# Adding three biases on VectorE and GpSimd instead of on TensorE, in a fused linear-attention and mixture-of-experts layer

**Profile.** One profiled execution on the slowest core, in us unless ns is written; L12 is line 12 of the kernel. 1 busy time (PEld: TensorE's weight loads), 2 busy tenths in 40 slices (PEclk: granted clock), 3 DMA queues, 4 the chain that ended last, 5 costly groups with the idle time before them and its releaser, 6 DMA issues. The chain is left out here.

```text
span 686.8 us, 15289 instructions
## 1 busy us (share of the span) xinstructions
PE 554.4 (81%) x5108; PEld 498.4 (73%) x5108; DVE 406.0 (59%) x1306; ACT 366.8 (53%) x775; POOL 333.0 (48%) x375
## 2 busy tenths in 40 slices
PE   3868869788577986979787877797899789999970
PEld 3656758677466976878677877697787668999960
DVE  3555557565645775667565666577558835555540
ACT  3646664555436653665466555655374436545530
POOL 2043344731551646444754557255646764555532
PEclk9999799899879999989998999899899989999995
DMA  5112113101120322313141314131222332334332
GB/s 170 39 32 77 62 32 98 62 29 31 56 65 22 64 55 64 71 32 71 64 86 25 74 47 91 16 78 47 59 53 55 79 63 47 57 55 78 49 47 23
DMA packets 27195, 39.95 MB, mean 58 GB/s; under 512 B 3968, under 2 KB 20352, under 8 KB 27104
## 3 DMA queue, kind: packets, MB, share of 16 engines
q0 software_dynamic: 14784, 24.11, 18.0%
q1 hardware_dynamic: 12304, 14.72, 6.7%
q10 hardware_dynamic: 32, 0.13, 0.1%
HBM read 19.05 MB, written 20.04 MB: 57 GB/s over the span
## 5 line engine op out<-in xcount | busy, mean ns | idle before, releaser
L543 POOL DMA_INDIRECT out<-late,tok_of x63 | 101.5, 1612 | 79.7 <-DMA out<-late,tok_of 56.2
L1023 DVE TENSOR_TENSOR work<-ps,cst 128x512 f32<-128x512 f32 x128 | 81.8, 681 | 0.0
L940 ACT ACTIVATE late<-ps,w_of 128x256 f32<-128x256 f32 x63 | 29.8, 473 | 92.6 <-DMA out<-late,tok_of 48.2
L531 POOL DMA_INDIRECT late<-xs_rows,block_row x63 | 63.9, 1014 | 21.5 <-issue 18.5
L579 PE MATMUL ps<-q_eo,k_map 32*128 32x256 f32 x512 | 42.3, 450 | 37.7 <-DVE xbT_lo L1262 21.6
L519 POOL DMA_INDIRECT xs_rows<-rows,row_at x56 | 55.9, 999 | 31.7 <-DVE row_at L1154 18.4
L1266 DVE TENSOR_TENSOR hbT_lo<-ps,hbT_hi 128x256 fp32r<-128x256 f32 x63 | 26.8, 425 | 55.0 <-ACT hbT_hi L933 54.1
L579 PEld LDWEIGHTS ps<-q_eo,k_map 32*128 32x128 f32 x512 | 26.5, 207 | 44.0 <-issue 23.6
L1262 DVE TENSOR_TENSOR xbT_lo<-ps,xbT_hi 128x256 fp32r<-128x256 f32 x63 | 26.4, 420 | 46.1 <-ACT xbT_hi L922 45.9
L477 POOL TENSOR_TENSOR rstd<-var,minus_half 128x2 f32<-128x2 f32 x16 | 11.6, 723 | 83.5 <-DVE var L1002 83.5
L558 PE MATMUL ps<-dn_hi,hbT_hi 128*128 x126 | 37.9, 301 | 4.6 <-DVE hbT_lo L1266 4.5
(11 more groups left out here) (245 smaller groups left out, 2079.8 us busy)
## 6 DMA issues: line engine op xcount, KB each, us to landing
x_in<-in_x SPq DMA_DIRECT2D x16, 256.0 KB, 3.0
out<-x SPq DMA_DIRECT2D x16, 256.0 KB, 2.3
late<-in_w_up SPq DMA_DIRECT2D x9, 256.0 KB, 2.8
late<-in_w_down SPq DMA_DIRECT2D x9, 256.0 KB, 3.0
late<-in_w_att SPq DMA_DIRECT2D x4, 256.0 KB, 5.0
late<-xs_rows,block_row POOLq DMA_INDIRECT x63, 2.9
out<-late,tok_of POOLq DMA_INDIRECT x63, 3.8
xs_rows<-rows,row_at POOLq DMA_INDIRECT x56, 2.6
```

The source lines that it names most:

```text
L531: pool.indirect_dma_start(xs[k % XS_RING].bitcast(I32), None, xs_rows, bass.IndirectOffsetOnAxis(block_row[:, k:k + 1], 0)).then_inc(gathe ...
L543: pool.indirect_dma_start(out, bass.IndirectOffsetOnAxis(tok_of[:, k:k + 1].bitcast(U32), 0), y[k % Y_RING], None, compute_op=ALU.add).the ...
L940: act.activation(y[k % Y_RING], bank(p)[:, 0:D], ACT.Copy, scale=w_of[:, k:k + 1]).then_inc(freed(p), 1)
L1023: dve.tensor_tensor(work[:, k % 4, :, :], bank(a)[:, :].rearrange("p (j n) -> p j n", j=4), causal.unsqueeze(1).to_broadcast([P, 4, P]), A ...
```

**Old kernel.**

| what | value |
|---|---|
| time, median of 3 runs | 688.79 us (687.67 to 689.76) |
| time of the profiled execution | 688.63 us |
| span of the profiled execution | 686.8 us |
| PE busy (TensorE products) | 554.4 us, 81%, 5108 instructions |
| PEld busy (weight loads) | 498.4 us, 73% |
| DVE busy (VectorE) | 406.0 us, 59%, 1306 instructions |
| ACT busy (ScalarE) | 366.8 us, 53%, 775 instructions |
| POOL busy (GpSimd) | 333.0 us, 48%, 375 instructions |
| mean granted clock of TensorE, as a share of full speed | 0.922 |
| share of the span on the chain that ended last: PE, DMA, DVE | 14%, 5%, 4% |

**Reference program.**

```python
# attention, on layernorm(x): 16 heads of 16, causal linear attention
q = elu(xn @ Wq.T + bq) + 1;  k = elu(xn @ Wk.T + bk) + 1
v = xn @ Wv.T + bv
kv_cum, k_cum = cumsum(k (x) v), cumsum(k)          # over the tokens
out = (q . kv_cum) / max(q . k_cum, 1e-6)
x = x + (out @ Wo.T + bo)

# feed-forward, on xf = layernorm(x): one shared expert, 2 of 8 routed ones
shared = silu(xf @ sh_up_w + sh_up_b) @ sh_down_w + sh_down_b
topk_w, topk_i = top_k(softmax(xf @ gate_w.T), 2)   # then made to sum to one
y = sum over the chosen e of w_e * (silu(xf @ up_w[e] + up_b[e]) @ down_w[e] + down_b[e])
x = x + (y + shared)
```

**Modification.** The set-out rows for `bv`, `bo` and `sh_down_b` are dropped from `brow`, and the products with them at `V`, `OP` and `Y`. A new tensor `btok` holds the three rows on all 128 partitions, loaded by one DMA of 384 KB ahead of the load of the remaining bias rows. GpSimd adds `bo` to a unit of `x_in` after ScalarE has normalized it, and `sh_down_b` to a unit of `x2` after both its chunks have been normalized. V's eviction moves from ScalarE to VectorE, which adds `bv` as it evicts. Two small tiles now lie in the buffer `h`.

```diff
-        brow = sb("brow", [P, NE + 2, D], F32R)
+        brow = sb("brow", [P, NE, D], F32R)
+        btok = sb("btok", [P, 3, D])
...
+        brow_raw, brow_low = h[:, 0, :], h[:, 1, :]
...
-            sp.dma_start(brow_raw[:, :], b_rows).then_inc(bias_loaded, 16)
+            sp.dma_start(btok[:, :, :], b_tok).then_inc(btok_loaded, 16)
+            sp.dma_start(brow_raw, b_rows).then_inc(bias_loaded, 16)
...
+                if name == "LN1":
+                    if k == 0:
+                        pool.wait_ge(btok_loaded, 16)
+                    pool.wait_ge(xn_ready, k + 1)
+                    at = x_in[:, k % X_RING, :, :]
+                    pool.tensor_tensor(at, at, btok[:, 1, :].unsqueeze(1).to_broadcast([P, 2, D]),
+                                       ALU.add).then_inc(x_biased, 1)
                 if name == "Z":
+                    pool.wait_ge(x2n_ready, 2 * k + 2)
+                    at = x2[:, k % X2_RING, :, :]
+                    pool.tensor_tensor(at, at, btok[:, 2, :].unsqueeze(1).to_broadcast([P, 2, D]),
+                                       ALU.add).then_inc(x2_biased, 1)
                     pool.wait_ge(h_hi_ready, k + 1)
...
                 if name == "V":
...
-                        pe.matmul(half, ones_rows[:, 0:P], brow[:, NE + 1, :], start=True, stop=False,
-                                  skip_group_check=True)
...
-                                                 att_hi[2][:, kc, :], att_lo[2][:, kc, :], False, kc == KC - 1)
+                                                 att_hi[2][:, kc, :], att_lo[2][:, kc, :], kc == 0, kc == KC - 1)
...
-                    pe.matmul(dst[:, 0:D], ones_rows[:, P:2 * P], brow[:, NE + 1, :], start=True, stop=False,
-                              skip_group_check=True)
...
-                        pe.matmul(half, ones_rows[:, P:2 * P], brow[:, NE, :], start=True, stop=False,
-                                  skip_group_check=True)
...
-                if name == "V":
-                    act.wait_ge(filled(p), fills(p))
-                    if k >= 2:
-                        act.wait_ge(filled(("AV", 2 * k - 3)), fills(("AV", 2 * k - 3)))
-                    act.activation(v_slot[:, k % 2, :, 0:H * VW].rearrange("p i (h w) -> p i h w", h=H)[:, :, :, 0:DH],
-                                   bank(p)[:, :].rearrange("p (i h d) -> p i h d", i=2, h=H),
-                                   ACT.Copy).then_inc(freed(p), 1)
...
-                if (name, k) == ("K", 0):
-                    rows_of(NE + 1)
-                    rows_of(NE)
...
+                if name == "V":
+                    dve.wait_ge(filled(p), fills(p))
+                    if k == 0:
+                        dve.wait_ge(set_up, 5)
+                        dve.wait_ge(btok_loaded, 16)
+                    if k >= 2:
+                        dve.wait_ge(filled(("AV", 2 * k - 3)), fills(("AV", 2 * k - 3)))
+                    dve.tensor_tensor(v_slot[:, k % 2, :, 0:H * VW].rearrange("p i (h w) -> p i h w", h=H)[:, :, :, 0:DH],
+                                      bank(p)[:, :].rearrange("p (i h d) -> p i h d", i=2, h=H),
+                                      btok[:, 0, :].rearrange("p (h d) -> p h d", h=H).unsqueeze(1).to_broadcast(
+                                          [P, 2, H, DH]), ALU.add).then_inc(freed(p), 1)
...
                     dve.wait_ge(filled(p), fills(p))
+                    dve.wait_ge(x_biased, u + 1)
...
-                    dve.wait_ge(x2n_ready, 2 * k + 2)
+                    dve.wait_ge(x2_biased, k + 1)
...
```

More of the change, by code:

```diff
@@ L53 @@
                       ("base", NE), ("start", NE), ("block", 22), ("row", 22), ("dummy", 22), ("tok", NC),
-                      ("ones_up", P), ("ones_down", P), ("row_of", NE + 2), ("row_hi", 1), ("row_lo", 1), ("bqk", 2 * KC),
+                      ("ones_up", P), ("ones_down", P), ("row_of", NE), ("row_hi", 1), ("row_lo", 1), ("bqk", 2 * KC),
                       ("bsh", KC), ("bup", NE * KC)):
@@ L234, with build @@
 assign_banks()
-def build(nc, x, w_att, w_up, w_down, w_gate, consts, b_rows, blank_rows, out):
+def build(nc, x, w_att, w_up, w_down, w_gate, consts, b_rows, b_tok, blank_rows, out):
     with ExitStack() as ctx:
@@ L254, in build @@
         dn_hi, dn_lo = sb("dn_hi", [P, NE, KC, D], F32R), sb("dn_lo", [P, NE, KC, D], F32R)
-        brow = sb("brow", [P, NE + 2, D], F32R)
-        brow_raw, brow_hi, brow_low = sb("brow_raw", [P, D]), sb("brow_hi", [P, D], F32R), sb("brow_low", [P, D])
+        brow = sb("brow", [P, NE, D], F32R)
+        btok = sb("btok", [P, 3, D])
+        brow_hi = sb("brow_hi", [P, D], F32R)
         ones_rows = sb("ones_rows", [P, 2 * P], F32R)
@@ L356, in build @@
         const_loaded, bias_loaded, rows_blank = sem("const_loaded"), sem("bias_loaded"), sem("rows_blank")
+        btok_loaded, x_biased, x2_biased = sem("btok_loaded"), sem("x_biased"), sem("x2_biased")
         mat_loaded = [sem(f"mat_loaded{i}") for i in range(5)]
@@ L607, in attention @@
                         pe.wait_ge(mat_lo, 3)
-                        pe.wait_ge(brow_ready, 2)
                     for i in range(2):
                         half = dst[:, D * i:D * (i + 1)]
-                        pe.matmul(half, ones_rows[:, 0:P], brow[:, NE + 1, :], start=True, stop=False,
-                                  skip_group_check=True)
                         for kc in range(KC):
                             last = split_product(half, xT_hi[:, kc, P * i:P * (i + 1)], xT_lo[:, kc, P * i:P * (i + 1)],
-                                                 att_hi[2][:, kc, :], att_lo[2][:, kc, :], False, kc == KC - 1)
+                                                 att_hi[2][:, kc, :], att_lo[2][:, kc, :], kc == 0, kc == KC - 1)
                 if name == "KT":
@@ L663, in attention @@
                     pe.wait_ge(freed(("OT", k)), fills(("OT", k)))
-                    pe.matmul(dst[:, 0:D], ones_rows[:, P:2 * P], brow[:, NE + 1, :], start=True, stop=False,
-                              skip_group_check=True)
                     for kc in range(KC):
                         last = split_product(dst[:, 0:D], oT_hi[:, kc, :], oT_lo[:, kc, :], att_hi[3][:, kc, :],
-                                             att_lo[3][:, kc, :], False, kc == KC - 1)
+                                             att_lo[3][:, kc, :], kc == 0, kc == KC - 1)
                 if name == "X2T":
@@ L718, in feed_forward @@
                         at = slice(P * i, P * (i + 1))
-                        pe.matmul(half, ones_rows[:, P:2 * P], brow[:, NE, :], start=True, stop=False,
-                                  skip_group_check=True)
                         for kc in range(KC):
                             last = split_product(half, h_hi[:, kc, at], h_lo[:, kc, at], shdn_hi[:, kc, :],
-                                                 shdn_lo[:, kc, :], False, kc == KC - 1)
+                                                 shdn_lo[:, kc, :], kc == 0, kc == KC - 1)
                 if name == "DZ":
@@ L754, in feed_forward @@
                         pe.wait_ge(mat_lo, NMAT)
-                        pe.wait_ge(brow_ready, NE + 2)
+                        pe.wait_ge(brow_ready, NE)
                     expert[k] = pe.value_load(block_e[0:1, k:k + 1], min_val=0, max_val=NE - 1)
@@ L793, in rows_high @@
                 act.wait_ge(bias_loaded, 16)
-                act.activation(brow_hi[:, :], brow_raw[:, :], ACT.Copy).then_inc(rows_hi, 1)
+                act.activation(brow_hi[:, :], brow_raw, ACT.Copy).then_inc(rows_hi, 1)
             def rows_of(set_at):
@@ L951, in _ @@
             for name, k in ORDER:
-                if name in ("XN", "LN1", "Q", "K", "EXP", "QEO", "V", "KT", "AV", "OT", "NORM", "X2T"):
+                if name in ("XN", "LN1", "Q", "K", "EXP", "QEO", "KT", "AV", "OT", "NORM", "X2T"):
                     attention(name, k)
@@ L976, in rows_low @@
                 dve.wait_ge(rows_hi, 1)
-                dve.tensor_tensor(brow_low[:, :], brow_raw[:, :], f32(brow_hi[:, :]), ALU.subtract).then_inc(rows_lo, 1)
+                dve.tensor_tensor(brow_low, brow_raw, f32(brow_hi[:, :]), ALU.subtract).then_inc(rows_lo, 1)
                 dve.wait_ge(rows_lo, 1)
-                dve.tensor_scalar(brow_low[:, :], brow_low[:, :], const("row_lo"), None, ALU.mult).then_inc(rows_mixed, 1)
+                dve.tensor_scalar(brow_low, brow_low, const("row_lo"), None, ALU.mult).then_inc(rows_mixed, 1)
                 dve.wait_ge(rows_mixed, 1)
                 dve.scalar_tensor_tensor(out=brow_hi[:, :], in0=f32(brow_hi[:, :]), scalar=const("row_hi"),
-                                         in1=brow_low[:, :], op0=ALU.mult, op1=ALU.add).then_inc(brow_mixed, 1)
+                                         in1=brow_low, op0=ALU.mult, op1=ALU.add).then_inc(brow_mixed, 1)
             def per_token(ap, n):
@@ L1269, in _ @@
             for name, k in ORDER:
```

(8 more changed lines are left out.)

**Outcome.** The kernel now needs 2.6% more time.

The changed kernel took 705.29 us (median of 4 runs, 701.25 to 707.97) against 688.23 us before (4 runs): a ratio of 1.0255, 95% interval 1.0176 to 1.0333. The change costs about 17 us. The profiled execution took 707.97 us, the longest of the four.

The account below looks back on a forecast made before the run. It took TensorE, busy for 81% of the span, to set the pace over most of it. 688.8 - 8 (removed products) + 3 (GpSimd's sums) = 683.8 us; it predicted 684.0 us, range 677.5 to 691.0 us.

Parts of the forecast that it names:

- the removed products: On TensorE at V, attention output and shared output: 96 x 0.12 = 11.5 us less work, 70% counted, some 8 us gained.
- V on VectorE: V's eviction, 16 of about 0.69 us, moves from ScalarE: 11 us more on VectorE, about nothing on the path.
- about 3 us back: GpSimd's 32 sums, 41 us of work, delay h_lo and indirect transfers where GpSimd did not wait: about 3 us lost.
- due long before its reader: On GpSimd: the sum for x_in is due a pair of chunks before its reader; no separate size given.
- The start: At the kernel's start: two bias-row scalings leave ScalarE's path, the row load stands behind 384 KB more; counted as even.
- a way to a slower kernel: A third or more of GpSimd's 41 us delays adding transfers and statistics: 14 us or more back, about 692 us.

**Why the prediction was wrong.**

It forecast 684.0 us, from 8 us gained by the removed products, 3 us lost by GpSimd's sums and nothing for V on VectorE, with a range of 677.5 to 691.0 us. The kernel took 705.29 us.

**The main cause is that the 32 sums stand in GpSimd's order right ahead of the indirect transfers that pace the routed experts.** Added alone to the kernel before, they took it to 704.97 us from 688.58 us; taken out of the changed kernel, they brought it to 687.52 us; moved within GpSimd's order to where it waits for VectorE, with the same work, they brought the complete change to 692.02 us beside 689.59 us for the kernel before.

**The term that failed is the "about 3 us back" for the sums.** It measured some 18 us: 1.0255 / 0.9988 = 1.0267 of 688 us between the changed kernel with and without them. The reasoning named the right path, that a sum on GpSimd delays the indirect transfers behind it where GpSimd does not wait anyway, but sized it too small. It counted as room the 41.3 us that GpSimd waits for ScalarE's `h_hi` ahead of computing `h_lo`, in 9 of 16 cases. The other seven are not lighter versions of the same: GpSimd is packed there with the eight scatters of a routing step, and in six of them the sum for x2, h_lo and the sum for x_in follow each other without a gap. And where GpSimd does wait, only the sum for x2 goes into the room: the sum for x_in starts right behind h_lo in 13 of 16 cases, so that the gather before chunk 14 came 2.66 us after h_lo and not 1.43 us. At the routing step before chunk 12 the way from the last scatter to the first gather grew from 2.42 us to 4.85 us, and TensorE's wait for the gathered rows from 7.7 us to 10.0 us. That the sum for x_in is due long before its reader was true and beside the point: no wait ends on it, but what stands behind it pays.

**The delay is also paid more than once.** In the kernel with the sums added alone, 2.5 us of sums met 1.0 us of room; 1.5 us went through the adding transfer and ScalarE to TensorE, whose wait grew from 1.63 to 3.15 us; and behind it the products started 0.21 us apart instead of 0.115 us, the lower of the two clock levels, for 1.6 us more. The Trainium skill, "TensorE: Matmul & The Clock Gate", section "Loop structure matters more than you think", warns that TensorE goes cold with a "long DMA wait between every matmul"; these traces agree in kind, as the clock fell about 1 us after the 3.15 us wait had ended, though the wait was for ScalarE, which itself waited for a transfer. At the same place in all eight kernels profiled here it went the same way: with a wait of 1.18, 1.63 or 2.03 us the granted clock stayed at 1.00 up to the next chunk, with one of 2.24, 2.85, 2.92, 3.15 or 3.32 us it fell. The forecast had no term for the clock. In the profiled execution of the changed kernel, the one of four with the lowest clock, the mean was 0.895 against 0.922, about 40 us more at 1.2 GHz.

**The gain of the removed products was right in kind and too large.** The pitch of 0.11 to 0.12 us for a product of ones gives 11.5 us for 96, and 70% of it was counted, 8 us. With the products gone and nothing added, the gain was 0.71% (interval 0.31 to 1.11%), 4.9 us, or 2.8 us by the medians: a quarter to 43% of it. That kernel's TensorE was busy for 548.0 us against 554.4 us, and the clock seems to have taken something back: at chunk 20 TensorE waited 2.24 us instead of 1.63 us and then ran at the lower level.

**V on VectorE was counted as nothing and may cost a few us.** The eviction takes 0.68 us there, as forecast. It stands between the masking and the sum that forms x2. VectorE's timeline of the changed kernel, near 177 us:

```profile
175.87 1.28 DVE L1032 TENSOR_TENSOR work<-ps,cst 128x512 f32<-128x512 f32 x2
177.06 0.68 DVE L1023 TENSOR_TENSOR v_slot<-ps,btok 128x512 f32<-128x512 f32 x1
177.80 0.42 DVE L1056 TENSOR_TENSOR x<-ps,x_in 128x256 f32<-128x256 f32 x1
```

and of the kernel before at the same place:

```profile
175.30 1.28 DVE L1023 TENSOR_TENSOR work<-ps,cst 128x512 f32<-128x512 f32 x2
176.50 0.41 DVE L1046 TENSOR_TENSOR x<-ps,x_in 128x256 f32<-128x256 f32 x1
```

From the masking to x2 it takes 1.93 us instead of 1.20 us, 0.73 us more, and the statistics behind it start later by as much. With the sums out, the kernel with V on VectorE stood at 0.9988 of before and the one with V on ScalarE at 0.9929; the intervals (0.9956 to 1.0021 and 0.9889 to 0.9969) overlap, and the medians are 1.8 us apart. With the sums in and V left as it was, the loss was 1.72% instead of 2.55%. So the sign is likely and the size, 2 to 6 us, not shown.

**The sums also hold up VectorE, which the forecast had no term for.** VectorE's `rest`, all eight of them, in the kernel before and in the changed one:

```profile
L1105 DVE SCALAR_TENSOR_TENSOR rest<-chosen,r_e 128x32 f32<-128x32 f32 x8 | 2.5, 314 | 0.3
```

```profile
L1115 DVE SCALAR_TENSOR_TENSOR rest<-chosen,r_e 128x32 f32<-128x32 f32 x8 | 6.5, 815 | 0.3
```

Four of them take 1.2 us instead of 0.19 us, each while GpSimd runs the sum for x_in; 4.0 us in all, and gone when the sums are moved. At three of these four places the distance to the start of the next chunk changed by under 0.25 us, so little of the loss seems to lie here, but no run separates it.

**The start was right.** The changed kernel reaches its first masking at 25.48 us against 25.86 us: the later row load and the two saved scalings seem to even out, as forecast.

**The forecast named a way to a slower kernel, and had it too mild.** It had a third of GpSimd's 41 us come back and ended at 692 us. The sums cost about 18 us, 44% of their work.

Open: why the sums still cost 0.87% when 28 of 32 stand in idle stretches; the 5.1 us that the profiled execution of the changed kernel lost from chunk 30 to 31; and how the loss divides between the delay itself and the clock. Bounds can be estimated for the last: a product takes up to twice its pitch at the lower level, so at most half of the added time at it is lost. In the changed kernel (mean clock of four runs 0.902) that is at most 14 of 17 us; in the kernel with the sums and V left as it was (0.919) at most 2 of 10 us, so most of that loss is delay.

**What to carry to other kernels.**

An engine that is busy for half of the span can still be full just where it paces the others: before an operation is put on it, look at the timeline of the engine in each stage and count the idle time between the place of the new operation and the next thing that another engine waits for. An operation for which nobody waits is not free: it is paid by what stands behind it in the order. So choose its place by the engine's own idle stretches, between what it reads and what reads it; here that alone took the loss from 2.55% to 0.28%.

**What the runs showed of the hardware that was not expected.**

- A wait of TensorE of 3.15 us was followed by about 3 us of products at twice the pitch (0.21 us instead of 0.115 us), where behind the 1.63 us wait at the same place the pitch stayed at 0.115 us. A delay of 1.5 us became 3.06 us.
- Two sums on GpSimd that follow each other overlap in the records. In the kernel with the sums added alone and moved, near 325 us:

```profile
325.26 1.90 POOL L478 TENSOR_TENSOR x_in<-x_in,btok 128x512 f32<-128x512 f32 x1
326.50 1.90 POOL L484 TENSOR_TENSOR x<-x,btok 128x512 f32<-128x512 f32 x1
```

The second starts 1.24 us after the first, though each is shown with 1.90 us. The pitch is the price, not the duration. The Trainium skill, "GPSIMD Engine Reference", section "Instruction dispatch", says that an instruction's completion does not hold back the next one on GpSimd; the two rows agree.

- An operation of VectorE can be held up while a 128x512 sum runs on GpSimd: `rest` on 128x32 took 1.2 us instead of 0.19 us in four places of the changed kernel, `chosen` 0.96 us beside h_lo in the kernel before already, and `var` on 128x2 took 1.76 us instead of 0.17 us once with the sums moved.
- A 128x512 float32 sum takes 1.28 us on GpSimd and 0.68 to 0.69 us on VectorE, a ratio of 1.9. The Trainium skill, "GPSIMD Engine Reference", section "Key points", has VectorE "structurally ~2× faster" for such work; the traces agree.
